# Turning softmax numerators by an ordinary float32 product with the identity, with the scores issued one unit ahead

## The diff under test

The four blocks of a unit are turned by `pe.matmul` with the numerators as the stationary operand and the float32 identity as the moving one, instead of `pe.transpose` with the same operands. In each step TensorE issues the scores of the next unit ahead of the turning and the value products; at the end of a sequence these are the scores of the next sequence's first unit, behind the wait for its loaded operand rows.

```diff
+        def rows_ready(b):
+            for loaded in self.rows_loaded:
+                pe.wait_ge(loaded, 2 * 16 * (b + 1))
+
         def transposes(b, u):
             pe.wait_ge(self.p_ready, UNITS * b + u + 1 + S_RING)
 
             pe.wait_ge(self.lo_ready, UNITS * b + u + 1)
             for e in range(2):
                 for kt in range(QT):
-                    ins = pe.transpose(self.b_tr[u % 2][:, (e * QT + kt) * P:(e * QT + kt + 1) * P],
-                                       self.p[:, u % P_RING, e, self.pad + kt * P:self.pad + (kt + 1) * P],
-                                       m.ident[:, :])
+                    ins = pe.matmul(self.b_tr[u % 2][:, (e * QT + kt) * P:(e * QT + kt + 1) * P],
+                                    self.p[:, u % P_RING, e, self.pad + kt * P:self.pad + (kt + 1) * P],
+                                    m.ident[:, :], start=True, stop=True)
             ins.then_inc(self.t_full, 1)
...
         def one(b, j, first, last):
             next_banks = [] if last else banks(b + 1, 1 - j)
 
-            for loaded in self.rows_loaded:
-                pe.wait_ge(loaded, 2 * 16 * (b + 1))
+            if first:
+                rows_ready(b)
+                scores(b, j, 0)
             for step in self.steps(last):
-                if step < UNITS:
-                    scores(b, j, step)
+                if step + 1 < UNITS:
+                    scores(b, j, step + 1)
+                elif step + 1 == UNITS and not last:
+                    rows_ready(b + 1)
+                    scores(b + 1, 1 - j, 0)
                 for b_, _, u in self.unit(b, j, step - self.LAG_T, first):
                     transposes(b_, u)
```

## The program it belongs to

```python
qh, kh, vh = heads(x @ Wq), heads(latent_kv @ W_up_k), heads(latent_kv @ W_up_v)
scores = jnp.einsum('bhqd,bhkd->bhqk', qh, kh) * scale
scores = clip(scores) * decay          # layer 2 adds a Gaussian window, layer 3 relative keys
attn = jax.nn.softmax(scores, axis=-1)
out = jnp.einsum('bhqk,bhkd->bhqd', attn, vh)
x = x + out.transpose(0, 2, 1, 3).reshape(B, S, D_MODEL) @ Wo
```

## Where the time went without the edit

| stretch of the span, us | what runs | length | PE busy | DVE busy | ACT busy | granted clock |
|---|---|---|---|---|---|---|
| 66 to 620 | layer 0 attention | 554 | 489 | 478 | 341 | 0.64 |
| 1350 to 1960 | layer 2 attention | 610 | 562 | 506 | 480 | 0.53 |
| 2620 to 3200 | layer 3 attention | 580 | 504 | 492 | 420 | 0.52 |
| 1084 to 1260 | layer 1 experts | 176 | 122 | 79 | 27 | 0.96 |

### Profiler output for the unedited kernel

The page is one execution under the profiler, slowest core; times in us unless marked ns, Lnnn a source line. Parts: engine busy times, 40 slices in busy tenths (PEclk is TensorE's granted clock), DMA queues, the critical chain, the costliest instruction groups (busy, mean ns, idle before and its releaser), DMA issues. The chain is left out here.

```text
span 3565.3 us, 70512 instructions
## 1 busy us (share of the span) xinstructions
PE 2737.2 (77%) x17730; PEld 1978.2 (55%) x17730; DVE 2380.0 (67%) x8156; ACT 1817.9 (51%) x4276; POOL 1096.7 (31%) x1397
## 2 busy tenths in 40 slices
PE   4888888643766739999999578849688888889585
PEld 2555555432355626666666467734465566557585
DVE  5888888845454448888888722343588888888523
ACT  3666666503321138777777334423577777763121
POOL 2222222102115431111110271631555445520535
PEclk9965555555678955555555599969555555559698
DMA  3112211095006722111111177826455555546365
GB/s 84 37 35 44 44 35 35 18 421 247 0 31 179 196 60 46 36 36 36 36 36 36 64 212 196 226 75 273 109 137 134 134 132 135 127 113 101 119 185 154
DMA packets 499678, 388.29 MB, mean 109 GB/s; under 512 B 168150, under 2 KB 452412, under 8 KB 497492
## 3 DMA queue, kind: packets, MB, share of 16 engines
q1 hardware_dynamic: 485076, 356.11, 36.4%
q0 software_dynamic: 14336, 29.39, 2.8%
HBM read 183.70 MB, written 201.65 MB: 108 GB/s over the span
## 5 line engine op out<-in xcount | busy, mean ns | idle before, releaser
L552 ACT ACTIVATE scratch<-scratch 128x256 f32<-128x256 f32 x1536 | 695.9, 500 | 511.4 <-POOL scratch L736 223.5
L424 PE MATMUL bank<-ident,scratch 128*128 128x128 f32 x3072 | 829.3, 423 | 101.3 <-DVE scratch L620 84.7
L424 PEld LDWEIGHTS bank<-ident,scratch 128*128 128x128 f32 x3072 | 536.8, 212 | 414.3 <-ACT scratch L552 207.2
L620 DVE SCALAR_TENSOR_TENSOR scratch<-bank,scratch 128x512 f16<-128x512 f32 x768 | 524.2, 683 | 36.9 <-ACT scratch L560 23.9
L413 PE MATMUL bank<-keep 48*128 48x256 bf16 x1536 | 452.0, 396 | 65.8 <-issue 52.4
L443 PEld LDWEIGHTS bank<-scratch 128*128 128x128 f16 x6144 | 332.3, 113 | 111.9 <-DVE scratch L626 57.4
L560 ACT ACTIVATE scratch<-bank 128x512 f16<-128x512 f32 x512 | 297.9, 582 | 83.1 <-PE bank L424 68.4
L443 PE MATMUL bank<-scratch 128*128 128x27 bf16 (+1 forms) x6144 | 309.2, 186 | 40.2 <-DVE scratch L626 36.4
L2131 POOL DMA_INDIRECT scratch<-answers,scratch x224 | 211.9, 946 | 264.6 <-DMA answers<-scratch 176.0
L336 POOL CAST scratch<-scratch 128x512 bf16<-128x512 f32 x192 | 102.4, 534 | 579.6 <-ACT scratch L885 486.6
L909 ACT ACTIVATE scratch<-w_iota,scratch 128x256 f32<-128x256 f32 x512 | 275.2, 589 | 1.6 <-DVE scratch L937 1.6
(11 more groups left out here) (270 smaller groups left out, 4273.2 us busy)
## 6 DMA issues: line engine op xcount, KB each, us to landing
numerators<-scratch SPq DMA_DIRECT2D x256, 168.0 KB, 3.0
keep<-operand_rows SPq DMA_DIRECT2D x192, 192.0 KB, 4.3
arena<-in_experts SPq DMA_DIRECT2D x142, 256.0 KB
arena<-in_experts SPq DMA_DIRECT2D x107, 322.0 KB
relative_keys<-scratch SPq DMA_DIRECT2D x32, 832.0 KB, 3.5
dispatched<-arena SPq DMA_DIRECT2D x5, 5120.0 KB, 39.0
answers<-arena SPq DMA_DIRECT2D x5, 5120.0 KB, 100.1
operand_rows<-scratch SPq DMA_DIRECT2D x96, 192.0 KB, 2.1
```

Of the source, the lines that this page charges most:

```text
L424: ins = pe.transpose(self.b_tr[u % 2][:, (e * QT + kt) * P:(e * QT + kt + 1) * P], self.p[:, u % P_RING, e, self.pad + kt * P:self.pad + ( ...
L552: ins = act.activation(self.p[:, u % P_RING, e, self.numbers], self.s[:, u % S_RING, e, :], ACT.Exp, bias=self.ext[:, u % S_RING, e:e + 1] ...
L620: dve.scalar_tensor_tensor(self.pT[:, slot, 1, :], self.b_tr[u % 2][:, :], NUMERATOR_SCALE, self.pT[:, slot, 0, :], ALU.mult, ALU.subtract ...
```

## Forecast, written ahead of the run

TensorE was taken as the busiest engine, VectorE next, its 268 us idle time the ceiling. Waits of 75.3 and 85.6 us, about 160, less remaining waits and clock falls, gave 150 us of gain: 3410 us, between 3310 and 3530.

## Timing with the edit

Slower: a run takes 11.7% more time than it did.

The changed kernel takes 3978.62 us (median of 4 runs, 3969.79 to 3992.79), against 3565.36 us for the kernel before (median of 4 runs): a ratio of 1.1167, with a 95% interval of 1.1115 to 1.122. It is slower by about 413 us. Its profiled execution took 3985.74 us, with a span of 3983.9 us.

What follows compares the result with a forecast made beforehand.

Steps and rivals of the forecast that it cites:

- The lead takes the score product out of VectorE's way: Attention stages: scores issued one unit ahead spare VectorE its wait for scores in layer 0, 75.3 us.
- The other wait that was to go: Layer 2: VectorE's wait for turned numerators, 85.6 us, was counted among what can go.
- The products bring the clock of the expert stages: Attention stages: ordinary products bring the 0.96 clock granted in the expert stages, against 0.64 and 0.53 in the first two.
- TensorE then drops below VectorE, about 150 us of gain: Attention stages: scores, value products and projections take about half their array time, leaving VectorE the busier; 150 us expected.
- The mis-sized term: Turning of one unit on TensorE: eight product records take 1.09 us for 1.08 us before, if the expert clock comes.
- its 160: VectorE's waits that can go, 75.3 us in layer 0 and 85.6 us in layer 2, about 160 us.
- The strongest way to the other side: Attention stages: clock stays at half, 700 us more TensorE work less about 190 idle, near 4070 us; slower given 0.12.
- That a kernel saturated by ordinary products should not stay at half clock: Attention stages: the reason for holding the half-clock outcome near 4070 us unlikely.

## Afterwards

### Why the prediction was wrong

The prediction was 3410 us, faster; the time is 3979 us. The main cause is a closed chain between TensorE and VectorE in layer 2: the scores, issued one unit ahead (the lead), wait for a weighing on VectorE, the turning of the numerators is queued behind these scores, VectorE's copy of the turned numerators waits for the turning, and the next weighing stands behind the copy. A unit took 4.08 us in place of 2.55, and the stage grew from 650.1 to 1040.7 us, 391 of the 419 us by which the profiled span grew. With one move that opens the chain (VectorE weighs the scores before it copies the turned numerators, all else as in the changed kernel) the stage took 677.8 us and the kernel 3620 us.

- **The lead takes the score product out of VectorE's way: this step failed.** It was read from VectorE's wait for scores in layer 0, and there it holds in kind: the lead alone took layer 0 from 618.9 to 585.4 us, 33.5 us where the wait had 75.3. But the same queue serves layer 2, where a score bank is free only once it has been weighed and VectorE copies the turned numerators itself, ahead of weighing. There the lead moved a wait to the head of TensorE's queue, in front of work that VectorE was waiting for. The lead alone, with transposes, made layer 2 817.6 us and the kernel 4.5% slower. The other wait that was to go, VectorE's for turned numerators in layer 2, rose in the changed kernel from 85.6 to 466.8 us. The wait counts on a bank's release were in the program, and I followed them for layer 0 only.

- **The products bring the clock of the expert stages: held in large part outside the loop, and not in it.** With the product alone (scores in their old place), layer 2's granted clock was 0.83 for 0.53, TensorE being busy 599 us in both kernels: the same busy time, of transposes in one and of products in the other. Layers 0 and 3 of that kernel were granted 0.88 and 0.79, for 0.64 and 0.52 before. The product in place of the transpose is all that was changed there, so the clock came with the products, as the prediction took it from the 0.96 of the expert stages, though not to that height. Why products bring it was not shown. In the changed kernel, with the same products, the layer-2 stage stayed at 0.53. A reading of 1.00 beside transposes, in layer 0 of the kernel before, is taken up in the last section.

- **TensorE then drops below VectorE, about 150 us of gain: this step failed too.** The mis-sized term is the turning, which the sum left as it was, at 1.09 us of TensorE a unit for 1.08. With the product alone it took 1075.5 us over 768 units, 1.40 us each, against 829.3 us before, and the scores, which were to take half, fell only from 452.0 to 341.4 us. TensorE stayed above VectorE in layer 2 (599 us busy of 662, VectorE 536), VectorE's two waits that were to go stood at 87.9 and 98.3 us for 75.3 and 85.6, and the kernel took 3601.84 us, 1.2% slower than before. The eight records of a unit take 1.16 us at full clock (the same kernel, from 1422.44 us, in the 20 us at 1.00), as four transposes take 1.11 us at half (the kernel before, from 1701.88 us, in 20 us at a clock of 0.50), so nothing is gained in the turning itself; and what the faster scores, value products and projections give is paid back where the clock falls, as the eight records then take 2.07 us (the kernel with the product alone, from 1462.53 us, in the 20 us at a clock of 0.55). In layer 2 units ran at 2.0 to 2.2 us in full-clock stretches and at 3.3 us in half-clock ones, and the mean granted clock of the stage was 0.83, not the 0.96 of the expert stages. The prediction took some 10 us off its 160 for these falls and for the waits on ScalarE and on loads together.

- **The strongest way to the other side gave 4070 us, near the time, in the main by luck.** It had the products at half clock saturating TensorE in all three stages. Layers 0 and 3 ran at 0.92 and 0.77 and changed by -30.6 and +54.1 us. In layer 2 the clock did stay at 0.53, but TensorE was busy 823 of 1040 us and idle 217, waiting. Lengthening the turning in the loop by 2.07 - 1.11 = 0.96 us is what lifts the unit from 3.12 us (lead alone) to 4.08: together the two halves of the change cost layer 2 391 us, against 167.5 and 12.5 alone. The half clock has a large share in that. At full clock the eight records take 0.91 us less, some 230 us over the 255 steps, an estimate from the 2.07 and 1.16 us of these traces. What kept the clock at half in the loop was not tried. That a kernel saturated by ordinary products should not stay at half clock was my estimate, with no row of a saturated one behind it. The nearest to it here are layer 2 with the product alone, TensorE busy 599 of 662 us at 0.83, and with the weighing ahead of the copy, 606 of 679 us at 0.82. Neither stage stayed at half, but inside the first, from 1460 to 1480 us, TensorE was busy all 20 us at 0.55.

- **Layer 3** lost 54.1 us, 30.7 with the product alone and 10.4 with the lead alone, the last within the spread of runs. ScalarE makes the high parts there, and VectorE waited 92.1 us for them in the changed kernel, where this wait was 23.9 us in the whole run before; no run here isolates it, and the cause stays open.

### What to carry to other kernels

Before an instruction is issued earlier in the queue of an engine (in these timelines TensorE ran its work in the order of the program: the scores at 1700.52 us after 0.85 us of waiting, the turning behind them at 1701.06), write down what it waits for and what stands behind it, for every stage that uses the queue: if anything behind it feeds the engine that releases it, the lead closes a loop, and the stage can run no faster than that chain comes round. Two waits that face each other (here TensorE on VectorE's weighing, VectorE on TensorE's turning, 194 and 245 times in 256 units) and a unit that is as long as the chain between them are the sign of it. Work that is added to raise a clock has to be priced at both levels of that clock: here the eight records took 1.16 us where it read 1.00 and 2.07 us where it read 0.55.

### What the runs showed of the hardware that was not expected

An ordinary float32 product of a 128x128 block leaves two records, a transpose of it one: the turning's 3072 records became 6144. For the four blocks of a unit eight records took 2.07 us where the clock read 0.53 (layer 2 of the changed kernel) and 1.16 us where it read 1.00 (layer 2 with the product alone), and four transposes took 1.11 us at half (0.50, the kernel before, from 1701.88 us). So the product at full clock was no shorter than the transpose at half.

The granted clock and the durations do not always tell the same. In the kernel before, from 60 to 120 us, where the clock reads 1.00, not one turning record is shorter than 417 ns:

```profile
L424 PE MATMUL bank<-ident,scratch x92: 417/421/473, 66.2 to 119.7; 128*128 128x128 f32 x92
```

The score products of the same window take 389 to 418 ns. These are durations of the stages at 0.53, where the two medians are 421 and 393 ns. With the lead alone it came again: a clock of 1.00 from 60 to 120 us, and transposes with a median of 420 ns. Over the whole run of the kernel with the product alone, at a mean clock of 0.81, the median of the turning records was 275 ns, and of the scores 279. Why the reading is full in that stretch stays open; it is safer to read the duration of a known record beside the granted clock.
